# Norms with a centring matrix, gates inside the second norm, experts one sequence at a time, and retention in another order

**Trace summary.** The page is one execution under the profiler, slowest core; times in us unless marked ns, Lnnn a source line. Parts: engine busy times, 40 slices in busy tenths (PEclk is TensorE's granted clock), DMA queues, the critical chain, the costliest instruction groups (busy, mean ns, idle before and its releaser), DMA issues.

```text
span 3835.2 us, 154562 instructions
## 1 busy us (share of the span) xinstructions
PE 3693.5 (96%) x61387; PEld 2330.0 (61%) x61387; DVE 3172.0 (83%) x5421; ACT 2826.4 (74%) x6426; POOL 2559.3 (67%) x2466
## 2 busy tenths in 40 slices
PE   7998888999999999999999999999999999999999
PEld 4665555666646666556666556666466665566664
DVE  6886557999968999879999789998699997799996
ACT  6895456888848888658888478888488885688883
POOL 4553226888827888648888468887388885588882
PEclk9999999999999999999999999999999999999999
DMA  2000000000000000000000000000000000000000
GB/s 79 0 0 1 1 0 2 0 6 0 1 23 2 0 6 0 1 24 0 6 0 0 24 2 0 6 0 1 24 1 0 6 0 24 2 0 6 0 1 23
DMA packets 11668, 25.62 MB, mean 7 GB/s; under 512 B 2252, under 2 KB 6392, under 8 KB 10752
## 3 DMA queue, kind: packets, MB, share of 16 engines
q1 hardware_dynamic: 11520, 23.53, 1.7%
HBM read 21.43 MB, written 2.10 MB: 6 GB/s over the span
## 4 chain that ended last, share of the span: by engine, by line
PE 80%; DVE 2%; ACT 1%; issue 1%; POOL 1%; DVEq 0%; POOLq 0%; ACTq 0%
PE banks L1124 19%; PE banks L1105 18%; PE banks L1182 9%; PE banks L1163 9%; PE banks L1113 9%; PE banks L1084 6%; PE banks L1137 5%; PE banks L1093 3%; DVE w_t L1351 1%; PE banks L1214 1%; PE banks L1072 0%; PE banks L1064 0%; PE banks L1013 0%; POOL w_t L983 0%; DVE w_ss L1391 0%
## 5 line engine op out<-in xcount | busy, mean ns | idle before, releaser
L967 POOL TENSOR_TENSOR w_t<-w_t 128x512 f32<-128x512 f32 x768 | 980.8, 1287 | 374.4 <-DVE w_t L1351 280.8
L1351 DVE TENSOR_TENSOR w_t<-banks,w_tab 128x512 f32<-128x512 f32 x1512 | 943.4, 684 | 212.6 <-ACT w_sq L1505 204.9
L983 POOL TENSOR_TENSOR w_t<-w_t,w_rn 128x512 f32<-128x512 f32 x768 | 785.1, 1044 | 257.2 <-ACT w_rn L1547 249.5
L1105 PE MATMUL banks<-w_qk,w_xs 128*128 128x512 f32 x1512 | 812.3, 619 | 0.3
L1124 PE MATMUL banks<-w_vo,w_xs 128*32 128x256 f32 x12096 | 810.7, 385 | 0.8 <-issue 0.8
L1113 PEld LDWEIGHTS banks<-ident,w_t 128*128 128x128 f32 x3072 | 380.6, 140 | 417.7 <-issue 398.6
L1498 ACT ACTIVATE w_us<-banks 128x512 f32<-128x512 f32 x756 | 450.5, 596 | 160.8 <-PE banks L1124 156.3
L1113 PE MATMUL banks<-ident,w_t 128*128 128x128 f32 x3072 | 461.2, 273 | 12.5 <-POOL w_t L983 11.6
L1391 DVE TENSOR_REDUCE w_ss<-w_sq 128x16 f32<-128x1024 f32 x378 | 457.1, 1209 | 0.0
L1124 PEld LDWEIGHTS banks<-w_vo,w_xs 128*32 128x32 f32 x12096 | 316.0, 109 | 229.4 <-issue 65.1
L990 POOL TENSOR_TENSOR w_pr<-w_pr,w_rl 128x512 f32<-128x512 f32 x384 | 403.2, 1050 | 27.2 <-ACT w_rl L1552 27.2
(11 more groups left out here) (200 smaller groups left out, 5910.7 us busy)
## 6 DMA issues: line engine op xcount, KB each, us to landing
w_qk<-w_qk_in SPq DMA_DIRECT2D x6, 1024.0 KB, 4.8
w_v<-w_v_in SPq DMA_DIRECT2D x6, 512.0 KB, 5.7
w_o<-w_o_in SPq DMA_DIRECT2D x6, 512.0 KB, 6.4
m_w<-m_w_in SPq DMA_DIRECT2D x6, 342.0 KB
xT<-x_in SPq DMA_DIRECT2D x4, 512.0 KB, 5.4
out<-kept SPq DMA_DIRECT2D x8, 256.0 KB, 2.0
m_w<-m_w_in SPq DMA_DIRECT2D x6, 171.0 KB
r_tab<-r_tab_in SPq DMA_DIRECT2D x1, 512.0 KB
```

What stands on the lines that cost most here:

```text
L967: nc.gpsimd.tensor_tensor(v1, v1, v2[:, :, ::-1, :], ALU.add).then_inc(S["added"], 1)
L983: nc.gpsimd.tensor_tensor(v1, v1, rn[j % 2][:, i * HALF:(i + 1) * HALF].unsqueeze(2) .broadcast_to([P, HALF, WD]), ALU.mult).then_inc(S["n ...
L1105: nc.tensor.matmul(banks[:, i, :], x[:], wqk[:, i * INNER + hh * C:i * INNER + (hh + 1) * C], start=True, stop=True).then_inc(S["qk"], 1)
L1351: nc.vector.tensor_tensor(dst[j % 2][:, i * C:(i + 1) * C].rearrange("p (h d) -> p h d", d=WD), src, tab[:, 2 * t + cs, i * WD:(i + 1) * W ...
```

**Old kernel.**

| | us |
|---|---|
| median of 3 runs | 3838.73 (3838.52 to 3844.16) |
| the profiled execution | 3837.68, span 3835.2 |
| first matmul of the first norm | at 11.93 |
| second norm, first product's reader to last scaling | 341.50 to 357.72 |
| experts, gates chain and 16 sequences | 358.28 to 404.21 |
| third norm | 405.67 to 421.89 |
| retention | to 580.00 |
| entering norm, VectorE | 580.33 to 602.96 |

**Reference program.**

```python
def reference(x, ...):                       # x: 16 sequences x 256 positions x 128 features
    x = x + attention16(_layernorm(x))       # causal, 16 heads of 8
    x = x + experts(_layernorm(x))           # 8 experts, rank 64, gates from position 0
    x = x + retention(_layernorm(x))         # 4 heads, rotary, decay mask, RMS norm, SiLU gate
    x = x + six_layers(_layernorm(x))        # windowed attention and gated MLP
    return x

def experts(x):
    gates = softmax(top2_else_minus_inf(x[:, 0, :] @ Wr.T))     # one row of 8 per sequence
    mid = einsum('blh,erh->belr', x, A)
    out = einsum('belr,ehr->belh', mid, Bw)
    return x + einsum('be,belh->blh', gates, out)

def retention(x):                            # per sequence
    q, k = rotary(x @ Wq, x @ Wk); v = x @ Wv
    o = (q @ k.T * decay) @ v
    o = o / sqrt(mean(o * o) + 1e-5) * gn_weight
    return (o * silu(x @ Wg)) @ Wo
```

**Patch.** Five edits come together. The input x and a new matrix (identity minus 1/128) are requested in the first block, and the 110 counters (109 before) are raised by three engines and no longer by SyncE alone. In all four norms one product by that matrix centres the chunk; ScalarE squares five of eight chunks straight from PSUM, and for the three others VectorE copies and GpSimd squares; centred chunks stay in five banks. The second norm also normalises the first position of every sequence by itself and works out the gates between its chunks. The experts take one sequence per step, with the scaling of the next ahead. In retention GpSimd makes the ratio of an earlier sequence ahead of the sum of the rotated halves, TensorE applies Wo ahead of the head mean, and ScalarE takes the gate ahead of the squares. In the entering norm the copy of x moves from VectorE to GpSimd. In attention the two clearings of v stand behind the copies of x.

```diff
+CENTRED = 5
+FUSED = (3, 4, 7, 5)
+COPIED = (1, 3, 5)
+DIRECT = (0, 2, 4, 6, 7)
...
+    def count(eng, part):
+        for name in COUNTED[part::4]:
+            eng.sem_inc(sem(name), 1)
+
     with nc.Block() as block:
         @block.sync
         def _(sp):
-            for name in COUNTED:
-                sp.sem_inc(sem(name), 1)
+            sp.dma_start(centre_w[:], h["centre_w"]).then_inc(sem("centre_loaded"), 16)
+            for i, b in enumerate(range(0, B, 4)):
+                sp.dma_start(xT[:, b:b + 4, PAD:], h["x"][:, b:b + 4, :]).then_inc(sem(f"x_loaded{i}"), 16)
             sp.sem_inc(sem("m_residual"), NCH)
+
+        @block.tensor
+        def _(pe):
+            count(pe, 0)
+
+        @block.scalar
+        def _(act):
+            count(act, 1)
+            count(act, 2)
+
+        @block.gpsimd
+        def _(pool):
+            count(pool, 3)
...
+    e_gates = sb("e_gates", [B, E])
+    expert_norm(nc, sem, xT, norm, logv, centre_w, mean_w, eps_col, banks, e_wr, e_before, e_gates)
+    experts(nc, sem, xT, norm, banks, ident, e_a, e_b, e_spread, e_gates)
...
+    def centred_bank(c):
+        return banks[:, c % CENTRED, :]
+
+    def variance_bank(c):
+        return banks[:, CENTRED + c % (8 - CENTRED), :]
...
+            def centre(c):
+                if c >= CENTRED:
+                    pe.wait_ge(scaled, passed(done + c + 1 - CENTRED))
+                nc.tensor.matmul(of(centred_bank(c)), centre_w[:], stream(c), start=True, stop=True).then_inc(centred, 1)
+
             def variance(c):
-                pe.wait_ge(squared, passed(done + c + 1))
-                nc.tensor.matmul(banks[:, c, :], mean_w[:], chunk(logv, c), start=True, stop=True).then_inc(var_in, 1)
-
+                if c in COPIED:
+                    pe.wait_ge(pooled, passed(in_copied(c)))
+                else:
+                    pe.wait_ge(squared, passed(in_direct(c)))
+                if c >= 8 - CENTRED:
+                    pe.wait_ge(logged, passed(done + c + 1 - (8 - CENTRED)))
+                nc.tensor.matmul(variance_bank(c), mean_w[:], chunk(logv, c), start=True, stop=True).then_inc(var_in, 1)
+
+            if loads:
+                pe.wait_ge(sem("centre_loaded"), 16)
             for c in range(NCH):
                 if loads:
                     pe.wait_ge(sem(f"x_loaded{c // 2}"), 16)
-                nc.tensor.matmul(of(banks[:, c, :]), mean_w[:], stream(c), start=True, stop=True).then_inc(mean_in, 1)
...
+                centre(c)
...
+            def copy(c):
+                dve.wait_ge(centred, passed(done + c + 1))
+                nc.vector.tensor_copy(chunk(norm, c), centred_bank(c)).then_inc(copied, 1)
+
             def scale(c):
                 dve.wait_ge(inverse, passed(done + c + 1))
-                dve.wait_ge(centred, passed(done + c + 1))
-                nc.vector.tensor_tensor(chunk(norm, c), chunk(norm, c), chunk(logv, c), ALU.mult).then_inc(scaled, 1)
+                if c in COPIED:
+                    dve.wait_ge(copied, passed(in_copied(c)))
+                    source = chunk(norm, c)
+                else:
+                    source = centred_bank(c)
+                nc.vector.tensor_tensor(chunk(norm, c), source, chunk(logv, c), ALU.mult).then_inc(scaled, 1)
 
             for c in range(NCH):
-                dve.wait_ge(mean_in, passed(done + c + 1))
-                nc.vector.tensor_tensor(of(chunk(norm, c)), stream(c), of(banks[:, c, :]), ALU.subtract)\
-                    .then_inc(centred, 1)
+                if c in COPIED:
+                    copy(c)
                 if c >= 2 * BEHIND:
                     scale(c - 2 * BEHIND)
...
+            for c in COPIED:
+                pool.wait_ge(copied, passed(in_copied(c)))
+                nc.gpsimd.tensor_tensor(chunk(logv, c), chunk(norm, c), chunk(norm, c), ALU.mult).then_inc(pooled, 1)
 
         @block.scalar
         def _(act):
+            def square(c):
+                act.wait_ge(centred, passed(done + c + 1))
+                nc.scalar.activation(chunk(logv, c), centred_bank(c), ACT.Square).then_inc(squared, 1)
+
+            def invert(c):
+                act.wait_ge(var_in, passed(done + c + 1))
+                nc.scalar.activation(chunk(logv, c), variance_bank(c), ACT.Ln, bias=eps_col[:]).then_inc(logged, 1)
+                act.wait_ge(logged, passed(done + c + 1))
+                nc.scalar.activation(chunk(logv, c), chunk(logv, c), ACT.Exp, scale=-0.5).then_inc(inverse, 1)
+
             nc.scalar.preload_act_table_set("natural_log_exp_and_others")
             for c in range(NCH):
-                act.wait_ge(var_in, passed(done + c + 1))
-                nc.scalar.activation(chunk(logv, c), banks[:, c, :], ACT.Ln, bias=eps_col[:]).then_inc(logged, 1)
-                act.wait_ge(logged, passed(done + c + 1))
-                nc.scalar.activation(chunk(logv, c), chunk(logv, c), ACT.Exp, scale=-0.5).then_inc(inverse, 1)
+                if c in DIRECT:
+                    square(c)
+                if c >= BEHIND:
+                    invert(c - BEHIND)
+            for c in range(NCH - BEHIND, NCH):
+                invert(c)
...
-            for i in range(2):
-                nc.gpsimd.memset(v[i][:], 0.0).then_inc(S["cleared"], 1)
...
                 nc.gpsimd.tensor_copy(xa[b][:], norm[:, b * T:(b + 1) * T]).then_inc(S["xcopy"], 1)
+                nc.gpsimd.memset(v[b][:], 0.0).then_inc(S["cleared"], 1)
...
+def expert_norm(nc, sem, sb, xT, norm, logv, centre_w, mean_w, eps_col, banks, wr, before, gates):
...
+        return banks[:, CENTRED + c % (2), :]
...
+            nc.tensor.matmul(banks[:, side, 0:B], centre_w[:], firsts, start=True, stop=True).then_inc(G["first_mean"], 1)
+            for c in range(NCH):
+                centre(c)
+                if c == 1:
+                    pe.wait_ge(G["first_squared"], 1)
+                    nc.tensor.matmul(banks[:, side, B:2 * B], mean_w[:], spread2[:], start=True, stop=True)\
+                        .then_inc(G["first_var"], 1)
+                if c >= BEHIND:
+                    variance(c - BEHIND)
+                if c == 3:
+                    pe.wait_ge(G["first_scaled"], 1)
+                    nc.tensor.matmul(banks[0:B, side, 2 * B:2 * B + E], first[:], wr[:], start=True, stop=True)\
+                        .then_inc(G["logits"], 1)
+            for c in range(NCH - BEHIND, NCH):
+                variance(c)
...
+            dve.wait_ge(G["first_mean"], 1)
+            nc.vector.tensor_copy(first[:], banks[:, side, 0:B]).then_inc(G["first_centred"], 1)
+            dve.wait_ge(G["first_centred"], 1)
+            nc.vector.tensor_tensor(spread2[:], first[:], first[:], ALU.mult).then_inc(G["first_squared"], 1)
+            copy(1)
+            dve.wait_ge(G["first_inverse"], 1)
+            nc.vector.tensor_tensor(first[:], first[:], deviation[:], ALU.mult).then_inc(G["first_scaled"], 1)
+            copy(3)
+            dve.wait_ge(G["logits"], 1)
+            nc.vector.tensor_copy(lg[:], banks[0:B, side, 2 * B:2 * B + E]).then_inc(G["copied"], 1)
+            scale(0)
+            dve.wait_ge(G["copied"], 1)
+            nc.vector.tensor_reduce(top[:], lg[:], AX, ALU.max).then_inc(G["topped"], 1)
+            nc.vector.tensor_tensor(ahead[:], other, own, ALU.is_gt).then_inc(G["compared"], 1)
+            nc.vector.tensor_tensor(ties[:], other, own, ALU.is_equal).then_inc(G["tied"], 1)
+            copy(5)
+            dve.wait_ge(G["topped"], 1)
+            nc.vector.tensor_scalar(ex[:], lg[:], top[:], None, ALU.subtract).then_inc(G["lowered"], 1)
+            scale(1)
...
+            dve.wait_ge(G["inverted"], 1)
+            nc.vector.tensor_scalar(gates[:], ex[:], tot[:], None, ALU.mult).then_inc(G["gates"], 1)
+            scale(7)
...
+            nc.scalar.preload_act_table_set("natural_log_exp_and_others")
+            act.wait_ge(G["first_var"], 1)
+            nc.scalar.activation(deviation[:], banks[:, side, B:2 * B], ACT.Ln, bias=eps_col[:])\
+                .then_inc(G["first_logged"], 1)
+            act.wait_ge(G["first_logged"], 1)
+            nc.scalar.activation(deviation[:], deviation[:], ACT.Exp, scale=-0.5).then_inc(G["first_inverse"], 1)
+            for c in range(NCH):
+                if c == 6:
+                    act.wait_ge(G["lowered"], 1)
+                    nc.scalar.activation(ex[:], ex[:], ACT.Exp).then_inc(G["exped"], 1)
...
+def experts(nc, sem, sb, xT, norm, banks, ident, ea, eb, spread, gates):
...
+            def iteration(b, k, live, more):
+                if live(0):
                     pe.wait_ge(gated, passed(b + 1))
-                    pe.wait_ge(made, passed(i * 2))
+                    if live(2):
+                        pe.wait_ge(made, passed(b - 1))
                     for c in range(EC):
                         last = nc.tensor.matmul(banks[:, k, 0:P], ea[:, c, :], bg[k][:, c, :],
```

(216 more changed lines are left out.)

111 lines of the change are left out of this document (54 added, 57 removed).

**Predicted.** Only the first 603 us change, with TensorE bounding retention once the ratio comes early. Start 6, experts 9, retention 20, gates 2 and entering norm 3 sum to 40 us, to 3798.7; predicted 3798 us, range 3787 to 3812.

**Outcome.** Run time went down by 1.1%.

The kernel took 3799.22 us (median of 4 runs, 3796.39 to 3800.82), the one before 3839.94 (4 runs, 3838.52 to 3844.16): ratio 0.9892, interval 0.988 to 0.9905, 40.7 us less. The profiled executions span 3795.9 and 3835.2 us.

What follows compares the result with a forecast made beforehand.

Steps and rivals of the forecast that it cites:

- Retention: Retention loop: ratio made ahead of need, then TensorE bounds; 9.36 us a sequence becomes 8.0 with some waits, minus 20 us.
- Experts: Experts' loop: neighbouring sequences overlapped, two take 3.6 us instead of 4.70; minus 9 us.
- Start: Kernel start: x requested ahead of the counter increments, 4 us of flight kept, first product near 6; minus 6 us.
- Gates: Between second norm and experts: gates' chain leaves the path, the norm grows by about 1 us; minus 2 us.
- Norms: Four norms: no change in the first three, ScalarE becoming as long as TensorE; the entering norm loses 3 us.
- The sum: Whole kernel: 6 + 9 + 20 + 2 + 3 = 40 us less, six layers keeping their instructions.
- The way to slower: Norms and retention: ScalarE costs each norm 2 us, late squares make a sequence 11.0 us; 3855 us, slower given 0.02.

**Why the prediction was right.**

**The main cause.** The kernel takes 40.7 us less (3839.94 to 3799.22), and the largest part of it, about half, is that TensorE no longer stands idle in retention for squares that came late (1.62 us a sequence before): the stage went from 158.11 to 134.62 us, 23.5 of 44.1 us won ahead of the six layers. TensorE is now busy in 98% of 126 us of this loop, where it was in 82% of 140. With the three reorderings of retention alone taken back, it was 157.73 us again and the kernel took 3818.44. The second part is the experts, 39.82 to 27.84 us; with the pairs alone put back it was 39.87 and the kernel took 3809.53. The third is the start, 6.0 us; this is read from the timeline, and no run took it back.

**Retention (forecast: 8.0 us a sequence, 20 us).** It measured 7.69 us a sequence and 23.5 us. The bound was named rightly: TensorE's busy time of 7.7 us a sequence in the kernel before is what a sequence takes now. The forecast added 0.3 us of waits, and they did not come. The reason, however, was told too simply. The forecast spoke of GpSimd's ratio alone, made ahead of need. With that move alone retention took 145.57 us, and with the moves of TensorE and ScalarE alone 153.61; together they give 23.1 us where 12.2 and 4.1 would add up to 16.3. The forecast had VectorE's wait of 2.68 us for the ratio as the price. What held the loop was TensorE's wait for the squares, 1.62 us ahead of the head mean (the mean of the squares of o, retention's sums, over a head). In VectorE's queue o stood behind the product that needs the ratio, so the ratio's move makes o and the squares earlier; Wo (the output product) ahead of the head mean gives TensorE work until they come, but only if Wo's own input is ready, and that again needs the early ratio. What TensorE's and ScalarE's moves are worth each was not tried.

The Trainium skill says (PSUM — Partial Sum Buffer, Engine vs sequencer instructions) that the queues of ScalarE, VectorE and GpSimd are strictly first in, first out. By that rule, the trace agrees: in the kernel before the ratio's last input, the inverse, was ready at 467.25, but the ratio started at 470.02, 1.22 us after the sum ahead of it in the queue had started.

**Experts (9 us).** Measured 12.0. Two sequences were forecast at 3.6 us and take 3.01, hardly more than VectorE's own 2.7. The mis-sized term was the wait left after the overlap: 0.9 us for two forecast, 0.3 measured. Eight times 1.69 would be 13.5 us; the first sequences, with TensorE at its lower granted clock (0.5), and the last ones gain less.

**Start (6 us).** Measured 5.97, at the first product. The forecast kept the 4 us between request and product; they became 4.77. Requesting x earlier and spreading the counters over three engines were not tried apart. The first norm gave back 0.7 and attention 0.3. What of the 0.7 is the norm's new form can't be told: the same new code took 19.16 to 20.48 us in five executions, the old form 18.71 and 19.24.

**Gates (2 us).** Measured 2.0, but as a difference of two larger terms than forecast: 3.7 us off the path behind the norm, 1.8 on inside it, where ScalarE's first square now waits for the logarithm and exponential of the first positions. Of the 1.8, 0.3 would be the new form, if it costs here what it costs the third norm.

**Norms (no change in three, 3 us in the entering one).** The third norm is 0.3 us longer, 17.96 against 17.68, since ScalarE, which now also makes five squares, goes through the last chunks' logarithms and exponentials without a wait; the entering one is 2.0 shorter where 3 was forecast. With the old form put back in the first and third norm, the third took 17.68 again. So the centring product brings nothing there. In the entering norm the product came together with the move of the copy to GpSimd, and the two were not tried apart.

**The sum.** The terms forecast 40 us and the stages gave 44.1. The whole moved by 39.3 in the profiled executions, because the six layers, with the same instructions, took 4.8 us more (3237.0 against 3232.2). So the forecast of 3798 came within 1.2 us by luck in part: two deviations of about 4 us cancelled. Nor can the 4.8 be put down to the change: runs of one and the same kernel lie as far apart (3796.39 to 3800.82 us after, 3838.52 to 3844.16 before). In the profiled executions of five further kernels, made from this one by putting one part back, the layers took between 3233.9 and 3243.8 us, and in no order that goes with what was put back. One thing does go with the program: matmul rows of one line of these layers stand idle for "issue", that is, without a wait that the profile shows, 0.8 us in all in the kernel before and 3.4 to 4.0 in the kernel after and the five others. But it was 3.9 where the layers took 3233.9 us and 3.7 where they took 3243.8, so it does not explain the spread. What makes these gaps stays open.

**The way to slower** (ScalarE's list delays the norms by 2 us each, and the squares behind the gate hold the head mean) did not occur: in one sequence of the kernel after, ScalarE's gate ends at 453.03 and the table load behind it at 454.33, before o arrives at 454.58, so the squares wait for o and not for them.

**What to carry to other kernels.**

Find the engine that should bound a loop, take its busy time per turn as the floor, and look for the one wait on it that ends last; follow that wait back through all in-order queues, since every operation queued ahead of a link without being needed by it is part of the chain. Then move two things together: the links of the chain forward, and work of the bounding engine that needs none of them into the gap; here each alone gave 12.2 and 4.1 us, both 23.1. And compare by stages when several edits come together, because unchanged code can differ by several us from one execution to the next: four runs of one kernel lay between 3807.27 and 3813.49 us. A stage too needs a second look before its tenths are believed: the third norm repeated to 0.01 us, the first only to 1.3.

**What the runs showed of the hardware.**

VectorE's product of two SBUF operands grows when GpSimd works on SBUF at the same time: r_oT, the product of o and the ratio, took 0.81 us in the mean before and 1.62 after (between 440 and 530 us), where it starts 0.16 us after GpSimd's sum, in the turn at 451.96. It ends at 453.62, 0.55 us after that sum (451.80 + 1.27 = 453.07). VectorE's rotary product beside GpSimd's ratio, one operand of which comes from PSUM, stays at 0.69 us (450.71). Off the path this cost nothing here: o, behind it in VectorE's queue, still waited 0.28 us for TensorE. The Trainium skill says (SBUF — State Buffer, SBUF: two separate sides) that GpSimd and a VectorE operation with two SBUF inputs share one pair of ports as an exclusive lock, held for a whole instruction by whoever starts first; by that rule, the trace agrees, with the 0.55 us left after the sum's end. The kernel with the ratio's move alone shows both orders, in turn from one sequence to the next:

```profile
471.76 1.27 POOL L880 TENSOR_TENSOR r_rot<-r_rot 128x512 f32<-128x512 f32 x1
471.84 1.74 DVE L991 TENSOR_TENSOR r_oT<-r_o,r_ratio_buf 128x512 f32<-128x512 f32 x1 [0.22 <-POOL r_ratio_buf L876]
...
480.00 0.69 DVE L991 TENSOR_TENSOR r_oT<-r_o,r_ratio_buf 128x512 f32<-128x512 f32 x1
480.17 1.65 POOL L880 TENSOR_TENSOR r_rot<-r_rot 128x512 f32<-128x512 f32 x1 [0.21 <-DVE r_rot L986]
```

Where the sum starts first it takes 1.27 us and the product 1.74; where the product starts first it takes 0.69 and the sum 1.65. In the second norm the same shows on a small operation: e_ties, 16 x 64 elements, took 1.05 us beside GpSimd's squares and 0.21 before.

The six layers, whose instructions are the same in all programs, took from 3232.2 to 3243.8 us in seven profiled executions, one of each kernel. That spread of 11.6 us is more than most terms of such a sum.
